# A Mamba scan stage in a graph network: three of sixteen B products per chunk made by GpSimd instead of VectorE

## The edit

GpSimd makes the products with B of states 3, 11 and 14 of each chunk, VectorE the other 13, and TensorE spreads B only for these. GpSimd issues the product of a state behind its product with C of three states before. The rows of B are now stored to DRAM beside those of C, and a DMA broadcasts the one row that GpSimd needs next into a single buffer, `B_sb`. Room for it comes from packing some small constants into buffers that exist already.

```diff
+    BY_POOL = (3, 11, 14)
+    EARLY = 3
...
+        B_sb = a.sb("B_sb", [P, CHUNK], F32)
...
+        def by_pool(m):
+
+            c, n = divmod(m, STATE)
+            return c * len(BY_POOL) + sum(1 for p in BY_POOL if p <= n)
+
+        def by_vector(m):
+            return m + 1 - by_pool(m)
...
-                sp.dma_start(C_d[:, nodes(k)], dbc[STATE:ROWS, :]).then_inc(C_stored, 16)
+                sp.dma_start(BC_d[:, nodes(k)], dbc[0:ROWS, :]).then_inc(C_stored, 16)
+
+            def load_B(m):
+                c, n = divmod(m, STATE)
+                if by_pool(m) > 1:
+                    sp.wait_ge(driven, by_pool(m) - 1)
+                sp.dma_start(B_sb[:, :], B_d[n:n + 1, nodes(c)].broadcast_to([P, CHUNK])).then_inc(B_loaded, 16)
...
+            load_B(BY_POOL[0])
             for m in range(UNITS):
                 c, n = divmod(m, STATE)
...
                 if m + CRING < UNITS:
                     load_C(m + CRING)
+                if n in BY_POOL[:-1]:
+                    load_B(m - n + BY_POOL[BY_POOL.index(n) + 1])
+                if n == STATE - 1 and c + 1 < STEPS:
+                    load_B(m + 1 + BY_POOL[0])
...
+            def drive(m):
+                c = m // STATE
+                pool.wait_ge(du_ready, c + 1)
+                pool.wait_ge(B_loaded, 16 * by_pool(m))
+                if m >= XRING:
+                    pool.wait_ge(X_used, m - XRING + 1)
+                pool.tensor_tensor(X[m % XRING][:, :, :], du[c % 2][:, :, :], per_tile(B_sb[:, :]), ALU.mult)\
+                    .then_inc(driven, 1)
...
                 pool.tensor_tensor(x, x, per_tile(C[m % CRING][:, :]), ALU.mult).then_inc(hC_ready, 1)
+                if n + EARLY in BY_POOL:
+                    drive(m + EARLY)
...
             def spread(m):
...
+                if n in BY_POOL:
+                    return
                 if m > 0:
-                    pe.wait_ge(B_used, m)
+                    pe.wait_ge(B_used, by_vector(m - 1))
...
             def drive(m):                                  # VectorE
                 c, n = divmod(m, STATE)
+                if n in BY_POOL:
+                    return
...
-                dve.wait_ge(B_spread, m + 1)
+                dve.wait_ge(B_spread, by_vector(m))
...
-                dve.wait_ge(B_used, m + 1)
+                if n in BY_POOL:
+                    dve.wait_ge(driven, by_pool(m))
+                else:
+                    dve.wait_ge(B_used, by_vector(m))
```

More of the change, by code:

```diff
@@ L866, in mamba_stage @@
     x1_g = dram["x1"].rearrange("(g t p) f -> g p t f", p=P, t=GROUP)
-    C_d = dram["dt"][0, 0:STATE, :]
+    BC_d = dram["dt"][0, 0:ROWS, :]
+    B_d, C_d = BC_d[0:STATE, :], BC_d[STATE:ROWS, :]
     with Arena(nc, "mamba") as a:
@@ L872, in mamba_stage @@
         w_out = a.sb("w_out", [P, D, FEAT], F32)
-        pick = a.sb("pick", [PARTS * ROWS, ROWS], BF16)
         Gx = a.sb("Gx", [P, TILES, 2, FEAT], F16)
@@ L879, in mamba_stage @@
         w_dt, bias_in = w_rows[DT0:DT0 + RANK, :], w_rows[0:DT0, 0:P]
-        bias = a.sb("bias", [DT0, P], BF16)
-        minus = [a.sb(f"minus{k}", [DT0, DT0], BF16) for k in range(PARTS - 1)]
+        bias = w_rows[0:DT0, P:P + P // 2].bitcast(BF16)
+        pick = w_rows[0:DT0, 2 * P - ROWS // 2:2 * P].bitcast(BF16)
+        minus = [w_rows[0:DT0, P + P // 2:P + P // 2 + DT0 // 2].bitcast(BF16), a.sb("minus1", [DT0, DT0], BF16)]
         cvec = a.sb("cvec", [P, 2 + D * (TAPS + 3)], F32)
@@ L900, in mamba_stage @@
         C = [a.sb(f"C{k}", [P, CHUNK], F32) for k in range(CRING)]
+        B_sb = a.sb("B_sb", [P, CHUNK], F32)
         xt = a.sb("xt", [P, BLOCKS, FEAT], F32)
         state = a.sb("state", [P, STATE, D], F32)
-        half = a.sb("half", [P, BLOCKS], F32)
+        tiny = a.sb("tiny", [P, 5, BLOCKS], F32)
+        half, h_rstd, x_rstd, h_nb, x_nb = (tiny[:, k, :] for k in range(5))
         D1 = kept["deg"]
@@ L906, in mamba_stage @@
         mv = a.sb("mv", [P, BLOCKS, 2], F32)
-        h_rstd, x_rstd = (a.sb(f"{k}_rstd", [P, BLOCKS, 2], F32) for k in "hx")
-        h_nb, x_nb = (a.sb(f"{k}_nb", [P, BLOCKS], F32) for k in "hx")
         xin = [X[g // 2][:, g % 2, :].rearrange("p (t f) -> p t f", t=GROUP) for g in range(GROUPS)]
@@ L957, in mamba_stage @@
         B_used = a.sem("B_used")
+        B_loaded = a.sem("B_loaded")
+        driven = a.sem("driven")
         C_loaded = [a.sem(f"C_loaded{k}") for k in range(CRING)]
@@ L1075, in rstd_of @@
                 pool.wait_ge(var, var_count)
-                pool.tensor_scalar(rstd[:, :, 0], mv[:, :, 1], EPS, None, ALU.add).then_inc(root, 1)
+                pool.tensor_scalar(rstd[:, :], mv[:, :, 1], EPS, None, ALU.add).then_inc(root, 1)
                 pool.tensor_scalar(nb[:, :], mv[:, :, 0], -1.0, None, ALU.mult)
                 pool.wait_ge(root, 2 * count - 1)
-                pool.tensor_tensor(rstd[:, :, 1], rstd[:, :, 0], half[:, 0:BLOCKS], ALU.pow).then_inc(root, 1)
+                pool.tensor_tensor(rstd[:, :], rstd[:, :], half[:, 0:BLOCKS], ALU.pow).then_inc(root, 1)
                 pool.wait_ge(root, 2 * count)
-                pool.tensor_tensor(nb[:, :], nb[:, :], rstd[:, :, 1], ALU.mult).then_inc(offset, 1)
+                pool.tensor_tensor(nb[:, :], nb[:, :], rstd[:, :], ALU.mult).then_inc(offset, 1)
             def h_power(k):
@@ L1337, in normalize_h @@
                 for b in range(BLOCKS):
-                    last = act.activation(h[:, b, :], h[:, b, :], ACT.Identity, scale=h_rstd[:, b, 1:2],
+                    last = act.activation(h[:, b, :], h[:, b, :], ACT.Identity, scale=h_rstd[:, b:b + 1],
                                           bias=h_nb[:, b:b + 1])
@@ L1344, in normalize_x @@
                 for b in range(BLOCKS):
-                    last = act.activation(xt[:, b, :], xt[:, b, :], ACT.Identity, scale=x_rstd[:, b, 1:2],
+                    last = act.activation(xt[:, b, :], xt[:, b, :], ACT.Identity, scale=x_rstd[:, b:b + 1],
                                           bias=x_nb[:, b:b + 1])
@@ L1365, in first_tap @@
                 if d == 0 and k >= 2:
-                    act.wait_ge(B_used, STATE * (k - 1))
+                    act.wait_ge(B_used, (STATE - len(BY_POOL)) * (k - 1))
+                    act.wait_ge(driven, len(BY_POOL) * (k - 1))
                 act.wait_ge(xc_ready, D * k + d + 1)
@@ L1406, in first_part @@
                 if k >= 2:
-                    act.wait_ge(B_spread, STATE * (k - 1))
+                    act.wait_ge(B_spread, (STATE - len(BY_POOL)) * (k - 1))
                 act.activation(bc[k % 2][:, :], dbc[0:DT0, :], ACT.Copy).then_inc(bc_part, 1)
```

## The computation

```python
u = silu(xconv)                                   # [4096, 256]
dbc = u @ w_xp
dt = softplus(dbc[:, :8] @ w_dt + b_dt)
B, C = dbc[:, 8:24], dbc[:, 24:]                  # 16 states each
dA = exp(dt[:, :, None] * A[None])
dBu = dt[:, :, None] * B[:, None, :] * u[:, :, None]
def step(hst, inp):
    dAt, dBut, Ct = inp
    hst = dAt * hst + dBut
    return (hst, hst @ Ct)
_, ys = lax.scan(step, zeros((256, 16)), (dA, dBu, C))
y = (ys + u * D_skip) * silu(z)
```

## The kernel as it stood

| | before |
|---|---|
| measured time, median of 3 | 1639.37 us (1639.05 to 1641.38) |
| time of the profiled execution | 1644.72 us |
| span of the profile | 1643.1 us |
| VectorE busy in 500 to 580 us | 72.02 of 80 us |
| ScalarE busy in 500 to 580 us | 58.34 of 80 us |
| GpSimd busy in 500 to 580 us | 60.69 of 80 us |
| TensorE busy in 500 to 580 us | 71.36 of 80 us |

### One profiled run, no edit

One profiled execution on the slowest core, in us unless ns is written; L12 is line 12 of the kernel. 1 busy time (PEld: TensorE's weight loads), 2 busy tenths in 40 slices (PEclk: granted clock), 3 DMA queues, 4 the chain that ended last, 5 costly groups with the idle time before them and its releaser, 6 DMA issues. The chain is left out here.

```text
span 1643.1 us, 25746 instructions
## 1 busy us (share of the span) xinstructions
PE 1370.2 (83%) x8588; PEld 925.4 (56%) x8588; DVE 1115.1 (68%) x2124; ACT 1001.2 (61%) x1796; POOL 492.9 (30%) x313
## 2 busy tenths in 40 slices
PE   5799799577888988889876489974899994899996
PEld 5688688322343433434332145543788883788885
DVE  2766567406888989989899533326767675777776
ACT  1878578235767767677674310006788783887873
POOL 1011000225877778777786311110000000000000
PEclk9899899787999999999899889986999997999998
DMA  8999910301222222222222365532100102112121
GB/s 113 110 119 115 97 33 13 88 6 40 62 68 78 72 64 65 71 78 72 65 70 73 89 165 164 156 93 64 33 19 26 31 13 65 46 32 64 32 58 33
DMA packets 153587, 113.15 MB, mean 69 GB/s; under 512 B 8072, under 2 KB 132016, under 8 KB 153264
## 3 DMA queue, kind: packets, MB, share of 16 engines
q1 hardware_dynamic: 118608, 89.30, 19.3%
q0 software_dynamic: 34864, 23.07, 13.5%
q10 hardware_dynamic: 48, 0.02, 0.0%
HBM read 135.13 MB, written 10.78 MB: 89 GB/s over the span
## 5 line engine op out<-in xcount | busy, mean ns | idle before, releaser
L1590 DVE TENSOR_TENSOR_SCAN mamba_X<-mamba_dA,mamba_state,mamba_X 128x512 f32<-128x512 f32 x256 | 314.3, 1269 | 37.8 <-ACT mamba_dA L1434 34.8
L1110 POOL TENSOR_TENSOR mamba_X<-mamba_X,mamba_C 128x1024 f32<-128x1024 f32 x128 | 300.9, 2354 | 125.1 <-ACT mamba_state L1467 117.8
L1242 PE MATMUL mamba_y<-mamba_X,kept_ident 128*128 128x512 f32 x512 | 250.8, 613 | 30.2 <-POOL mamba_X L1110 20.0
L439 PE MATMUL gat_bank<-gat_G,gat_m 128*128 128x259 f16 x2048 | 236.5, 279 | 26.3 <-issue 10.5
L439 PE MATMUL spread_bank<-spread_G,spread_m 128*128 128x260 f16 x2048 | 232.1, 276 | 30.5 <-DVE spread_m L641 26.7
L439 PE MATMUL mix_bank<-mix_G,mix_m 128*128 128x256 f16 x2048 | 230.2, 276 | 29.8 <-DVE mix_m L641 25.8
L439 PEld LDWEIGHTS gat_bank<-gat_G,gat_m 128*128 128x128 fp8e4 x2048 | 202.5, 99 | 60.3 <-issue 28.2
L439 PEld LDWEIGHTS spread_bank<-spread_G,spread_m 128*128 128x128 fp8e4 x2048 | 199.5, 98 | 63.1 <-issue 32.0
L439 PEld LDWEIGHTS mix_bank<-mix_G,mix_m 128*128 128x128 fp8e4 x2048 | 202.2, 99 | 57.8 <-issue 32.1
L1434 ACT ACTIVATE mamba_dA<-mamba_dt,mamba_A 128x512 f32<-128x512 f32 x256 | 167.8, 678 | 58.4 <-DVE mamba_X L1590 54.8
L1558 DVE TENSOR_TENSOR mamba_X<-mamba_du,mamba_B 128x1024 f32<-128x1024 f32 x128 | 153.1, 1196 | 59.5 <-POOL mamba_du L1099 46.4
(11 more groups left out here) (291 smaller groups left out, 1597.2 us busy)
## 6 DMA issues: line engine op xcount, KB each, us to landing
mamba_C<-scratch_dt SPq DMA_DIRECT2D x128, 256.0 KB, 3.2
gcn_stage<-kept_adj SPq DMA_DIRECT2D x64, 256.0 KB, 2.7
kept_adj<-in_adjT POOLq DMA_DIRECT2D x7, 2048.0 KB, 42.6
spread_xt<-scratch_x SPq DMA_DIRECT2D x12, 256.0 KB, 3.8
mix_xt<-scratch_feat SPq DMA_DIRECT2D x12, 256.0 KB, 4.9
kept_adj<-in_xT SPq DMA_DIRECT2D x2, 1024.0 KB, 8.0
kept_adj<-in_adjT POOLq DMA_DIRECT2D x4, 512.0 KB, 10.2
gat_xt<-in_x SPq DMA_DIRECT2D x8, 256.0 KB, 6.7
```

Source lines behind the costliest of these rows:

```text
L439: mm = pe.matmul(bank[2 * b + k][:, 0:part_width(k, wide)], mask, Gw[k][:, GROUP * g + t, :], start=(g == 0 and t == 0), stop=(g == GROUPS ...
L1110: pool.tensor_tensor(x, x, per_tile(C[m % CRING][:, :]), ALU.mult).then_inc(hC_ready, 1)
L1242: mm = pe.matmul(ps_y[:, d, :], ident[:, :], X[m % XRING][:, d, :], start=(n == 0), stop=(n == STATE - 1))
L1590: dve.tensor_tensor_scan(x[:, d, :], dA[:, i % ARING, :], x[:, d, :], state[:, n, d:d + 1], ALU.mult, ALU.add).then_inc(scanned, 1)
```

## Forecast, written ahead of the run

VectorE was taken to set the pace of the fused stage's eight chunks. Seven chunks of +2 us, less 2.4 us in the last, gave +12 us: 1651 us, range 1625 to 1670.

## On the chip

The changed kernel takes 1689.65 us (1686.1 to 1691.0), 1639.59 us before: a ratio of 1.03, 95% interval 1.0282 to 1.0318. It is 50 us slower, where 12 us were forecast. Its profiled execution took 1686.1 us with a span of 1684.2 us, before 1644.72 and 1643.1 us, so the two traces differ by 41 of the 50 us.

A forecast was written before the change was run, and what follows sets the result against it.

The forecast's parts named there:

- the sum of GpSimd's burst: First tap sum to state 13's product with C: 7.9 us added against 4.7 idle, ending 3.2 us later, or 2.
- VectorE's saving: Per chunk, three products of 1.2 us leave VectorE: 3.6 us a chunk, 29 us in all.
- GpSimd's cost: Per chunk, three operations added to GpSimd, each costing what its product with C costs, 2.35 us.
- The late row: State 14's B row, requested only after state 11's product with C, makes GpSimd wait about 3.2 us to land.
- The turn of the chunk: TensorE adds state 13 before spreading B for the next chunk's second state, so VectorE waits: +2 us in seven chunks.
- The way to the other side: Queues between engines absorb the burst, VectorE keeps two of three products a chunk: 19 us faster, 1620 us; faster 0.27.

## Review

### Why the prediction had the side right and the size wrong

The kernel became 50.1 us slower (1639.59 to 1689.65), forecast were 12 us with a range up to 1670 us. The main cause is that GpSimd's three added products fall on the part of the chunk in which ScalarE and TensorE already wait for GpSimd. In a chunk of the changed kernel GpSimd's product with C of state 13 ends 43.5 us after the first tap sum and not 36.9, and the next chunk begins 6.6 us later. 27.9 us come from one badly placed request: with the B row of state 14 asked for two states earlier and nothing else changed the kernel took 1661.79 us. Nearly all the rest comes with the product of state 11: with GpSimd making those of 3 and 11 alone it took 1660.13 us, with 3 alone 1636.26. The product of 14 with its row in time costs nothing on top of that, though with 3 and 14 alone it took 1647.16 us.

- **The step that failed: the sum of GpSimd's burst.** The prediction put 2 x 2.35 us of products and 3.2 us of waiting against all 4.7 us for which GpSimd idles between the first tap sum and the end of state 13's product with C, which made that product 3.2 us late, and then took 1.2 us off for an earlier start: 2 us a chunk. The traces have 2 x 2.35 + 5.2 - 3.24 = 6.7 us, 6.6 measured, and nothing to take off. The wait was 5.2 us and not 3.2. Of the idle time only the last piece, 3.24 us, was used up, as the pieces of 0.84 and 0.63 us are waits for ScalarE, which came late itself. And the start did not move: from the scan of state 1 to the first tap sum it is 23.9 us in the same chunk of both kernels. Seven chunks of 6.6 us instead of 2 are 32 us. The last chunk, forecast to gain 2.4 us, lost 4.7 (from the scan of its state 0 to that of state 15 it took 64.6 us, 59.9 before), another 7 us. Together that is about the 38 us that were missed.
- **VectorE's saving.** Right in size, 1.2 us a product. That the one of state 3 would move the chunk's second half forward by 1.2 us was wrong. The gap between the scans of states 2 and 3 fell from 3.59 to 2.40 us, and the next rose from 3.61 to 4.76: VectorE reached the product of state 4 before TensorE, which has the adds behind the readout to do, had spread its B. GpSimd making one product a chunk, at state 3, gained 2.9 us of 9.6.
- **GpSimd's cost.** Right: 2.35 us each (2349 ns), and the other operations of VectorE and GpSimd kept their times: 1201 ns for VectorE's product (1196), 1269 ns for a scan, as before. The Trainium skill, "SBUF — State Buffer", section "Who interferes with whom", says that an instruction of VectorE with two inputs in SBUF contends with a GpSimd instruction that reads SBUF, and one with at most one does not. VectorE's product reads `du` from SBUF and B from PSUM, the scan X (and a start value per channel) from SBUF and the decay from PSUM; the trace agrees, with the unchanged times just given.
- **The late row.** That GpSimd would have to wait for the row of state 14 was right, the size was not. The wait was put at 3.2 us, the landing time of a row of C. It was 5.20 us in the chunk looked at, and 48 us in all. The row is the second of two requests that the same event releases, and rows of B land in 4.6 us.
- **What was left out: who waits for GpSimd at state 9.** The product of state 11 stands before the power of the variance and the product with C of state 9. ScalarE needs that power behind state 9 and has the decay of state 11 behind it, so the gap from 10 to 11 went from 3.60 to 5.70 us instead of falling. That is why GpSimd's short waits for ScalarE stayed. Putting the power first is no cure. The product with C of state 9 still ends 10.8 us after the start of its scan, 8.5 before, TensorE waits for it, and from the scan of state 10 to that of 13 the chunk takes 13.8 us in either order, 12.0 before. With the row late the other order gave 7.8 us, with the row in time 2.1 us; in the last chunk of the traces, the only one with a clear gain, it is 3.5 and 3.1 us.
- **What was left out: the clock.** The sum has no term for an add that becomes slower. In the turn of the chunk TensorE now idles 5.13 us for GpSimd, the granted clock is 0.50 behind it (1.2 GHz, where 2.4 is full), and the add of state 12 takes 3.78 us instead of 1.88. Adds of a state longer than 2.2 us were seen 5 times before the change and 19 times after; the mean granted clock from 400 to 900 us fell from 0.98 to 0.94. The Trainium skill, "TensorE: Matmul & The Clock Gate", section "What's actually happening", says that the throttled state is the default and activity releases it; by that rule an idle TensorE falls back to 1.2 GHz, and the trace agrees with the 0.50 above. In the changed kernel these slow adds are a consequence of the late products and hardly a cause: the add on which the next chunk hangs, that of state 13, took 1.98 us in all seven turns, and from the end of GpSimd's product to the scan of the next state 1 it is 7.0 us in six of them, as in those middle turns of the kernel before in which that add was not slow. With the row in time TensorE waits 3.1 us for state 13, where the changed kernel has at most 1.7, and there the clock does cost: the add of state 13 took 2.8 to 3.8 us in six of seven turns, and that scan came 8.7 us behind GpSimd's product in five of them.
- **The turn of the chunk.** Right in mechanism: GpSimd's late state 13 reached VectorE through TensorE's program order. From the scan of state 15 to that of the next state 1 it is 12.7 us in six of seven turns. In the first six turns of the kernel before it was 10.0 us where the add of state 13 was not slow and 11.4 to 11.7 where it was. With the row in time it is 12.9 us in five of seven turns. Of these 2.9 us more, 1.7 are the slow way from the add to the B (5.2 against 3.5 us), and the rest is VectorE coming 1.2 us earlier to the same wait.
- **The way to the other side,** that the queues would absorb the burst and the time fall to 1620 us, did not come about. Even with the power first and the row in time the kernel took 1659.64 us.

How many of the 20 us left in that last kernel are the clock was not isolated by a run, but the traces bound it. With the row in time a middle chunk takes 71.4 us, against 67.8 us for a chunk of the kernel before without a slow add. State 13's product with C is 1.9 us late of that, and the slow add costs the other 1.7 us. The kernel before pays for a slow add of state 13 in four turns of seven itself, so most of what is left in these chunks is GpSimd's lateness. With states 3 and 14 alone it is the other way round: chunks took 67.8 us without a slow add and 72 us with two.

### What to carry to other kernels

An engine that is idle a quarter of a stage has room only where its idle time lies: lay the timeline of the helper next to the new work, state by state, and look at who waits for the jobs that the new work is put in front of. Idle time of the helper soaks up new work only if nobody's late start moves it along: here 3.24 of 4.7 us did. Place the request of an operand by when its buffer is free, not by when the consumer comes round; here that alone was 28 us. And where TensorE waits longer for the helper than before, allow for its next matmuls at half the clock, and ask whether the path runs through them.

### What the runs showed of the hardware

TensorE's granted clock fell inside a stage in which it is busy 83 to 85% of the time. In the changed kernel an add behind a wait of 5.0 to 5.4 us took 3.4 to 3.8 us instead of 1.88. Behind waits of 3.1 us it took 2.8 to 3.8 us in some turns and 1.98 in others: with the row of state 14 in time 1.98 us in one turn of six, with GpSimd making states 3 and 14 alone 1.98 us in three of six. In the kernel before, behind waits of 2.5 us, it was 1.98 us in three turns and 3.3 to 3.6 us in four. Some adds took 3.78 us behind a wait of only 1.8 us. The length of the wait alone thus does not tell how long the add takes, and with states 3 and 14 equal chunks of one execution lasted 67.8 or 72 us.

A row of B, 256 KB in SBUF and requested directly behind a row of C of the same size, landed in 4.6 us (4.2 to 5.7), a row of C in 3.3 (medians over the changed kernel).
